# Two attention layers on 8 cores: five changes of order at the seams between stages

### Which function is being tuned?

```python
def xattn(x, inp, ...):                 # layer 0: queries from x, keys and values from the context
    q, k, v = x @ Wq + bq, inp @ Wk + bk, inp @ Wv + bv          # 16 heads of 32
    x = x + softmax(q k^T / sqrt(32)) v @ Wo + bo
    return x + gelu(x @ W1 + b1) @ W2 + b2

def decoder(x, memory, mask, ...):      # layer 1
    x = layernorm(x + mha(x, x, x, sa_*, mask))                  # self-attention, masked
    x = layernorm(x + mha(x, memory, memory, ca_*, None))        # cross-attention, 2048 keys
    return layernorm(x + relu(x @ w1 + b1) @ w2 + b2)
```

### What was edited?

GpSimd's addition of the output bias in self-attention waits until the first maxima's parts are done, and with it all that stands behind it in GpSimd's queue. ScalarE runs a one-column activation with Exp at the start of an attention, and one with the next stage's function at its end (Gelu, Sqrt). The refill of a key slot waits for the unit's last transposed scores instead of its last product with the values. In cross-attention 2, ScalarE splits Wo before it writes the first row of maxima. In the projection of query 2, the value piece comes behind the query products instead of before them.

```diff
@@ -833,7 +833,7 @@
 
 
 def attention(nc, const, tag, k_parts, q_parts, values, queries, wo, bias, y, masked=False, ahead=None, probs=8, pairs=4, feed=None,
-              pair_above=False, heads=4, side=None, fill=(), quads=None, vectors=None, keys=None):
+              pair_above=False, heads=4, side=None, fill=(), quads=None, vectors=None, keys=None, after=None):
 
 
 
@@ -977,6 +977,7 @@
             w_stage = [keys.weights_stage[:]]
         b_row = prob[:, PR - 1, 0:D]
         mx = core.sbuf("mx", [P, 2, QB * HALVES])
+        warm = core.sbuf("warm", [P, 1])
         top = core.sbuf("top", [P, QB])
         rest = core.sbuf("rest", [P, QB])
         parts = core.sbuf("parts", [P, QB, 3], BF16)
@@ -1089,7 +1090,7 @@
                 if side:
                     side.sync(sp, sum(fill["steps"][u * KB:(u + 1) * KB]))
                 if u + SLOTS < UNITS:
-                    sp.wait_ge(v_done, (u + 1) * PAIRS)
+                    sp.wait_ge(t_ready, 2 * (u + 1) * KB)
                     load(u + SLOTS)
             if vectors:
                 vectors.load(sp)
@@ -1122,6 +1123,8 @@
             pool.wait_ge(keys.minus_done, minus_ahead)
             if keys.weights is None:
                 pool.wait_ge(b_loaded, 16)
+                if side:
+                    pool.wait_ge(parts_done, 1)
                 nc.gpsimd.tensor_tensor(y, y, b_row.unsqueeze(1).broadcast_to([P, tiles, D]), ALU.add).then_inc(biased, 1)
             for i, (_, hi, lo) in enumerate(to_split):
                 pool.wait_ge(w_hi_done, i + 1)
@@ -1382,16 +1385,14 @@
                     wait_from(act, d_out, u)
                     nc.scalar.activation(d_odd[kept(u), :], ps_d[moved(u), 0:queries], ACT.Copy).then_inc(d_half, 1)
 
+            if keys.weights is None:
+                nc.scalar.activation(warm[:], const["ones"][:, 0:1], ACT.Exp)
             if side:
                 side.scalar(act, fill["start"] + sum(fill["tiles"]))
-                maxima(uses.index(("turn", 0)) % 2, 0)
             for i, (_, hi, _) in enumerate(to_split):
-                if i == len(to_split) - 1 and keys.weights is None:
-                    maxima(uses.index(("turn", 0)) % 2, 0)
                 act.wait_ge(w_loaded[i], 16)
                 nc.scalar.activation(hi[:], w_stage[i], ACT.Copy).then_inc(w_hi_done, 1)
-                if i == len(to_split) - 1 and keys.weights is not None:
-                    maxima(uses.index(("turn", 0)) % 2, 0)
+            maxima(uses.index(("turn", 0)) % 2, 0)
             for u in range(UNITS):
                 for k in range(KB):
                     if k == 1 and u > 0 and not side:
@@ -1413,6 +1414,8 @@
                 cols = slice(part * P, (part + 1) * P)
                 act.wait_ge(last_divided, part + 1)
                 nc.scalar.activation(o_hi[:, KT - 1, cols], o_div[:, cols], ACT.Copy).then_inc(last_hi_done, 1)
+            if after:
+                nc.scalar.activation(warm[:], const["ones"][:, 0:1], after)
 
         @block.vector
         def _(dve):
@@ -2003,7 +2006,7 @@
                 attention(nc, const, f"attn0_{n}", k0, q_parts, values, tiles * P, p["Wo"], p["bo"], rows[n][:],
                           **({"heads": 2} if tiles * P <= OWN else {}), feed=const["feed"],
                           **({"quads": ("pool", "dve"), "pairs": 6} if tiles * P == FIRST else {}),
-                          pair_above=bool(side), keys=keys0 if side else None)
+                          pair_above=bool(side), keys=keys0 if side else None, after=ACT.Gelu_apprx_tanh)
                 with piece_memory("first") if side else nullcontext():
                     close_and_feed(nc, const, f"ff0_{n}", None, rows[n][:], tiles, p["b1"], p["b2"], ACT.Gelu_apprx_tanh, side=side)
 
@@ -2041,10 +2044,10 @@
                     vectors = NormVectors(nc, shared, f"close{tag}", t["g1"], t["be1"])
                     attention(nc, const, f"attn1{tag}", [k[:, 0:S] for k in k1], q1, v1, OWN, t["sa_ow"], t["sa_ob"],
                               own, masked=True, ahead=(t["ca_qw"], *wq) if side else None, probs=4, pairs=2 if side else 3, side=side,
-                              fill={"start": 2, "tiles": [1, 0, 1, 0], "steps": [1, 0, 1, 1, 0, 1, 0, 1, 0, 0, 1, 0], "end": 0}, vectors=vectors)
+                              fill={"start": 2, "tiles": [1, 0, 1, 0], "steps": [1, 0, 1, 1, 0, 1, 0, 1, 0, 0, 1, 0], "end": 0}, vectors=vectors, after=ACT.Sqrt)
                     close_attention(nc, const, f"close{tag}", own, OWN_TILES, vectors, side=side, fill=(1, 0), keys=keys)
                 project(nc, const, f"query2{tag}", [row_tiles[:OWN_TILES]], OWN, [
-                    Matrix("T", None if side else t["ca_qw"], t["ca_qb"], OWN, q2, split=wq)], side=side, fill={"turned": 1, "end": 0}, direct=keys)
+                    Matrix("T", None if side else t["ca_qw"], t["ca_qb"], OWN, q2, split=wq)], side=side, fill={"turned": 0, "end": 1}, direct=keys)
 
         cross_attend(0, q0_first, side)
 
@@ -2054,7 +2057,7 @@
 
             with joined(f"2{tag}", t["w1"], t["w2"]), ExitStack() as shared:
                 vectors = NormVectors(nc, shared, f"ff1{tag}_close", t["g2"], t["be2"], rows[0][:, OWN_TILES, :])
-                attention(nc, const, f"attn2{tag}", k2, q2, values, OWN, t["ca_ow"], t["ca_ob"], own, probs=4, pairs=3, feed=const["feed"], vectors=vectors, keys=keys)
+                attention(nc, const, f"attn2{tag}", k2, q2, values, OWN, t["ca_ow"], t["ca_ob"], own, probs=4, pairs=3, feed=const["feed"], vectors=vectors, keys=keys, after=ACT.Sqrt)
                 close_and_feed(nc, const, f"ff1{tag}", vectors, own, OWN_TILES, t["b1"], t["b2"],
                                ACT.Relu, (t["g3"], t["be3"]), out, out_stored)
```

### What did one profiled run look like?

How to read it: one execution, slowest core, us unless ns; L and a number is a source line. 1 busy time by engine, 2 the same in 40 slices (tenths; PEclk the granted TensorE clock), 3 DMA queues, 4 the chain that set the end, 5 groups by cost and what they waited for, 6 DMA issues and landing times. The chain is left out here.

```text
span 850.6 us, 11576 instructions; the slowest of 8 cores (836.5 to 850.6 us)
## 1 busy us (share of the span) xinstructions
PE 752.5 (88%) x4419; PEld 516.8 (61%) x4419; DVE 453.0 (53%) x656; ACT 379.7 (45%) x705; POOL 431.7 (51%) x235
## 2 busy tenths in 40 slices
PE   4999998889999999898998995979767999995994
PEld 3888886654444444336887874646534666653883
DVE  2345432667897878425443226445466777514563
ACT  4423222036666666645551512424313656663651
POOL 5211001167978797953533646326364567773450
PEclk9999999869999999898999897879865999998798
DMA  6998769941234443005430548330679164002430
GB/s 182 257 296 181 170 164 149 225 101 31 63 85 89 88 89 93 8 1 172 140 134 25 186 142 178 105 96 1 149 173 230 32 158 122 14 2 85 151 100 29
DMA packets 56303, 99.82 MB, mean 117 GB/s; under 512 B 6064, under 2 KB 31536, under 8 KB 53168
## 3 DMA queue, kind: packets, MB, share of 16 engines
q1 hardware_dynamic: 56240, 99.01, 46.0%
HBM read 76.71 MB, written 22.28 MB: 116 GB/s over the span
## 5 line engine op out<-in xcount | busy, mean ns | idle before, releaser
L1153 POOL TENSOR_TENSOR attn_pair<-attn_prob 128x768 f32<-128x768 f32 (+1 forms) x98 | 200.9, 2057 | 69.5 <-ACT attn_prob L1356 50.0
L1356 ACT ACTIVATE attn_prob<-attn_ps_t 128x384 f32<-128x384 f32 (+1 forms) x384 | 181.3, 524 | 110.5 <-PE attn_ps_t L1214 108.3
L1433 DVE TENSOR_REDUCE attn_mx<-sums 128x1 f32<-128x1024 f32 x148 | 176.7, 1216 | 64.5 <-PE sums L1182 63.8
L1214 PE MATMUL attn_ps_t<-attn_early_q_st,attn_early_k_st 99*128 99x384 f32 (+1 forms) x512 | 139.7, 366 | 10.7 <-ACT attn_prob L1356 7.5
L1214 PEld LDWEIGHTS attn_ps_t<-attn_early_q_st,attn_early_k_st 99*128 99x128 f32 x512 | 82.3, 196 | 107.1 <-ACT attn_prob L1356 88.3
L1182 PE MATMUL sums<-attn_early_k_st,attn_early_q_st 96*128 96x512 f32 x296 | 106.6, 458 | 7.8 <-PEq L473 5.2
L277 POOL MEMSET attn_early_k_st<- 3x4096 f32 (+1 forms) x6 | 31.3, 5216 | 91.9 <-DVE ctx_t_lo L780 79.2
L1182 PEld LDWEIGHTS sums<-attn_early_k_st,attn_early_q_st 96*128 96x128 f32 x296 | 57.6, 216 | 26.6 <-DVE attn_mx L1433 15.4
L1905 POOL TENSOR_TENSOR ff_w_lo<-feed_attn,ff_w_hi 128x1024 fp32r<-128x1024 f32 x16 | 41.4, 2592 | 46.5 <-ACT ff_w_hi L1845 46.5
L1885 DVE TENSOR_TENSOR ff_h_lo<-ff_h,ff_h_hi 128x384 fp32r<-128x384 f32 (+1 forms) x32 | 33.8, 1056 | 57.1 <-ACT ff_h L1859 57.1
L741 ACT ACTIVATE ctx_t_hi<-ctx_ps_y,columns 128x512 fp32r<-128x512 f32 (+1 forms) x36 | 24.3, 677 | 82.2 <-PE ctx_ps_y L686 68.0
(11 more groups left out here) (248 smaller groups left out, 1434.6 us busy)
## 6 DMA issues: line engine op xcount, KB each, us to landing
attn_early_k_st<-k_hi SPq DMA_DIRECT2D x64, 256.0 KB, 8.8
k_hi<-ctx_t_hi SPq DMA_DIRECT2D x32, 256.0 KB, 5.8
k_lo<-ctx_t_lo SPq DMA_DIRECT2D x32, 256.0 KB, 7.4
attn_early_k_st<-k_lo SPq DMA_DIRECT2D x32, 256.0 KB, 8.6
feed_attn<-in_L_xattn_W SPq DMA_DIRECT2D x16, 512.0 KB, 7.3
feed_attn<-in_L_xattn_w SPq DMA_DIRECT2D x16, 512.0 KB, 4.7
piece_stage<-in_ctx SPq DMA_DIRECT2D x8, 512.0 KB, 4.2
ctx_x<-in_ctx SPq DMA_DIRECT2D x3, 1024.0 KB, 10.7
```

Source lines behind the costliest of these rows:

```text
L1153: nc.gpsimd.tensor_tensor(pair[:, pair_slot(n), :], prob[:, slot_of(u, 2 * p), :], prob[:, slot_of(u, 2 * p + 1), :], ALU.add).then_inc(pa ...
L1214: mm = nc.tensor.matmul(to, k_slot(slot)[0:ROWS, g, k * P:(k + 1) * P], q_st[0:ROWS, slot, g * queries:(g + 1) * queries], start=True, sto ...
L1356: nc.scalar.activation(prob[:, slot_of(u, k), j * BANK:(j + 1) * BANK], ps_t[:, j, 0:BANK], ACT.Exp, scale=SCALE).then_inc(exp_done, 1)
L1433: nc.vector.reduce_max(mx[:, u % 2, n:n + 1], tile, AX.X).then_inc(s_done, 1)
```

### What were the times without the change?

| what | value |
|---|---|
| time, median of 3 runs | 853.6 us (850.71 to 855.81) |
| time of the profiled execution | 852.55 us |
| its span, slowest core (core 1) | 850.6 us |
| spans of the other cores | 836.5 to 848.5 us |
| mean granted TensorE clock, by core | 0.921 to 0.931 |
| PE busy | 752.5 us (88%) |
| VectorE, ScalarE, GpSimd busy | 453.0, 379.7, 431.7 us |
| PE's wait for the maxima's parts, 3 times | 12.7 us, longest 8.2 us |

### What happened to the run time?

Faster: a run takes 1.2% less time than it did.

The changed kernel takes 844.19 us (median of 4 runs, 839.63 to 846.86) against 854.1 us (4 runs, 850.71 to 855.81). The ratio is 0.9876, with a 95% interval of 0.985 to 0.9902: about 10 us faster, inside the range of the prediction and 2.4 us under its 846.6. In the profiled execution (844.56 us) the spans of the cores are 826.3 to 841.4 us, with clocks of 0.932 to 0.941.

A forecast was written before the change was run, and what follows sets the result against it. PE, busy 752.5 of 850.6 us, was taken as the bound, with gains only where it waits between stages: 4.9 + 1.5 + 1.0 + 0.3 = 7.7 us, reduced to 7, giving 846.6 us, range 842 to 851.

The forecast's parts named there:

- Refilled key slots: Earlier refill of key slots: no wait of PE is for a refilled slot, so 0 us.
- GpSimd's sums behind the maxima's parts: Start of self-attention: parts come near 523 instead of 528.6, the row of maxima starts at 525.4, not 529.8: 4.4 us.
- the Exp table: Start of self-attention: the Exp table, loaded earlier, gives about 0.5 us more.
- I expect little more from the clock: Start of self-attention: beyond 4.4 us for the row and about 0.5 for the table, the clock adds little.
- the small deduction of 0.7 us for what later loads give back: Whole kernel: later piece loads give back a little, so the summed 7.7 us is taken as 7 us.
- Query products ahead of the value piece: Query projection: products start near 609.3 instead of 612.33 but take over the slow-clock stretch: 1.5 us.
- Start of cross-attention 2: Wo split (1.9 us) and table load (1.28 us) leave the first exponential's way; PE waited only 0.92 us: 1 us.
- Sqrt table in the last feed-forward: Last feed-forward's norm: table off the path, but GpSimd's 2.35 us split holds VectorE's wide op: 0.3 us of 1.3.
- The Gelu table: Gelu table load: it was hidden already, so 0 us.
- The way to a slower kernel: Delayed loads cost self-attention its 4.9 us; Wo subtraction holds cross-attention 2's VectorE chain: about 858 us; slower by over 0.5%: 0.04.

### Why was the prediction right in its total and wrong in its parts?

The forecast was 846.6 us and the kernel took 844.19. The total holds because one missed term and one term that was much too large nearly made up for each other, which is luck; two further terms were forecast too small, by 1.9 and 0.8 us.

**Refilled key slots: forecast 0, measured 4.4 us. This is the main cause of the speedup, the largest of its parts.** With only the refill put back behind the last product with the values, the kernel took 849.75 us, a ratio of 0.993 against the 0.9876 of the full change, and self-attention with its projections went from 123.2 back to 127.6 us. Of these 4.4 us, 3.3 lie behind the first row of maxima, where the refill acts; the other 1.1 are within the scatter. The step that failed was the sentence "no wait of PE is for a refilled key slot". The list of waits of the kernel before held one of 4.4 us of PE for keys, and I took it for the first loads of the stage without looking where it stood. It stands in the middle of self-attention, at 559.15 us on core 1, where PE needs the keys of the fourth and last group of heads (there are three key slots). SyncE issued their loads only when the first group's last product with the values was done, 4.7 us behind the load ahead of it; the changed kernel issues them 0.4 us behind it. The wait fell from 4.4 to 1.5 us (mean of the cores), and the slow-clock stretch around and behind it became shorter.

**GpSimd's sums behind the maxima's parts: forecast 4.4 us, and 0.5 for the Exp table with them; kept 0.3 to 1.5.** The mechanism in front of the row was right: the small VectorE ops took 2.05 to 2.2 us beside a GpSimd op and 0.17 us without, and PE's wait fell from 8.2 to 2.3 us. (Only the first of the three long ops ended with a sum; the other two ended with the piece splits behind it, which the move postpones too.) The price at that spot was right too (undoing the move alone lengthened the way to the first row by 4.2 us). The step that failed was "I expect little more from the clock", and the small deduction of 0.7 us for what later loads give back. Behind the row, TensorE's granted clock over 21 us was 0.744 in place of 0.856, and PE waited 0.9 us (mean) for the second pair of exponentials, which stood behind a weight split whose load SyncE issues at a fixed place in its queue. Against the changed kernel with this move undone, PE's idle time behind the row grew by 1.4 us and the time lost to the clock by an estimated 2.6. So with this move alone the kernel before took 853.17 us (ratio 0.9983, 0.9965 to 1.0001), and self-attention with its projections was 1.0 us shorter; with this move alone undone the same stretch was 0.3 us longer. Timed on the slowest core, the undone move cost 3.3 us, with intervals that overlap; by the mean span of the cores it is worth 1.5 us either way. The Exp table was worth nothing there: from the row to the first exponential self-attention took 2.39 us both with and without the load, since PE's first scores came at the slow clock.

The Trainium skill's page "SBUF — State Buffer", section "Who interferes with whom", says that a VectorE instruction with two inputs in SBUF contends with a GpSimd instruction that reads SBUF, and that the second to issue blocks until the first ends. The trace of the changed kernel with this move undone agrees: on core 1 the op of 2.06 us that started at 522.03 ended with the GpSimd sum that ran from 521.72 to 524.06.

**Query products ahead of the value piece: forecast 1.5 us, measured 3.4.** The mechanism was right, and two sizes were off. I let the products start when the last transposed tile was split, 3 us earlier; they wait for each tile by itself and started 4.0 us earlier (mean of the cores). And I took 1.5 us for the slow clock, where 1.2 us were lost. The next stage also began 0.6 us sooner after them. With the piece alone put back in front the kernel took 847.43 us, and this stretch all of its 3.4 us more.

**Start of cross-attention 2: forecast 1.0 us, measured 1.8 us over the attention.** The first exponential came 2.36 us earlier. I priced the wait of PE in front of its second scores, 0.92 us. VectorE, whose maxima are fed by PE, had also stood idle for 1.55 us just behind that wait, and the changed kernel has no such wait there; that this idle time is the missing 0.8 us is argued and not shown. The split of Wo and the table load share the credit for the earlier exponential: putting either back moved it by 0.95 and 0.42 us. But the attention as a whole then grew by 0.1 and 0.5 us only, so no run here divides the 1.8 us between them.

**Sqrt table in the last feed-forward: forecast 0.3 us, measured 0.** The reason given was right: GpSimd's split holds VectorE's wide op, which ended at the same place with the load (1.45 us) and without it (2.87 us). The Gelu table was hidden, as forecast: ScalarE waited 1.7 us more for PE behind it.

**The way to a slower kernel** had two steps: self-attention gives back what the sums won, as later loads come late, and GpSimd's long subtraction for Wo holds VectorE's chain of parts in the second cross-attention. The first came in large part, but by another path: with the sums' move alone 2.7 of 3.7 us were given back, while the next load of query weights was issued 64.0 us after ScalarE's first copy of transposed rows in the self-attention's projections, against 63.9 before. The second nearly came. The chain began 0.06 to 0.49 us before the subtraction ended, and its first op took 0.17 to 0.24 us on seven cores and 0.51 on core 1, so at most 0.34 us was lost; a chain 4 us earlier would have met the whole subtraction. That it cost next to nothing is luck of timing, which the prediction did not work out.

What stays open: whether it is the wait for the second pair of exponentials that brings the slow clock back in self-attention. The granted clock over 21 us was low in all six kernels with the sums late (0.744 to 0.799) and in neither with the sums early (0.856, 0.861). Core by core it goes with that wait: of the 36 cores on which PE had it, in the eight kernels together, 35 saw the clock fall 11 to 15 us behind the row, after the wait had begun, and of the 28 without it one did. Eleven of these 28 belong to kernels with the sums late and kept their clock there. No run here moves the load of the query weights ahead of the key loads, which would take the wait away and test it.

### What carries over to other kernels?

Look up every wait of the bottleneck engine for a DMA in the timeline before it is given to a part of the kernel: a sum by name and line says who was waited for, not where. A slot can be refilled as soon as its last reader is done; a semaphore that counts something later puts off all the loads behind it, and here 4.7 us of delay became 2.7 us of wait for PE. And what is won in front of a stage with its own fixed chain (here SyncE's queue of loads) must be followed through that stage: 3.7 us won at the row were down to 1.0 at its end.

### What did the runs show of the hardware?

- A small VectorE op beside a GpSimd op waited for the end of it: 0.17 us became 2.0 to 2.3, also for 128x8 elements. The wide op of the last norm did the same, 0.74 us becoming 1.45 or 2.87, ending 0.55 us after GpSimd's end.
- A shorter wait did not mean a faster clock behind it. On core 1, after a wait of 8.2 us, the first two pieces behind the row took 4.6 and 3.0 us in the kernel before and 3.6 and 3.0 in the changed kernel with the sums' move undone; after waits of 2.3 and 2.3 us, in the changed kernel, they took 4.8 and 4.6, with matmuls of 512 columns mostly 0.43 us apart instead of 0.23. The Trainium skill's page "TensorE: Matmul & The Clock Gate", section "HAM oscillation — how this bites in real kernels", describes waits for data that bring the array back to its slow clock. The trace agrees in kind, with shorter waits, and not only for data: in the changed kernel the clock fell to the 1.2 GHz level where PE waited 0.35 us twice for maxima and then 0.3 to 1.6 us for exponentials. In the kernel before, with the same waits for maxima and none for exponentials, it stayed at the 2.4 GHz level there on all eight cores.
- Table loads took 1.28 us each in every kernel. Only one of them moved the first instruction that needed it, and by a third of its length (0.42 us).
